# Self attention scores by query: one head's rows at a time, two heads at once in two banks, in chunks of a pair of heads

**Trace summary.** How to read it: one execution, slowest core, us unless ns; L and a number is a source line. 1 busy time by engine, 2 the same in 40 slices (tenths; PEclk the granted TensorE clock), 3 DMA queues, 4 the chain that set the end, 5 groups by cost and what they waited for, 6 DMA issues and landing times.

```text
span 111.2 us, 2270 instructions; the slowest of 8 cores (110.8 to 111.2 us)
## 1 busy us (share of the span) xinstructions
PE 100.4 (90%) x822; PEld 61.5 (55%) x827; DVE 68.6 (62%) x215; ACT 63.1 (57%) x157; POOL 40.1 (36%) x81
## 2 busy tenths in 40 slices
PE   6997999988879999999999999798999989988991
PEld 2464855435443244568999976424445457435491
DVE  0799476646799994244395367699962645826511
ACT  4165183433477877964764864887879032284170
POOL 7598789999426800002724005000000014000600
DMA  2998999400000000000000000000000000000001
GB/s 80 140 302 261 343 336 310 147 0 6 0 3 0 0 0 0 6 0 0 0 0 0 6 0 3 0 0 0 0 6 0 0 0 0 6 0 0 0 0 47
DMA packets 2314, 5.56 MB, mean 50 GB/s; under 512 B 384, under 2 KB 1152, under 8 KB 2048
## 3 DMA queue, kind: packets, MB, share of 16 engines
q1 hardware_dynamic: 2160, 5.42, 16.5%
q10 hardware_dynamic: 144, 0.01, 0.1%
HBM read 5.30 MB, written 0.13 MB: 49 GB/s over the span
## 4 chain that ended last, share of the span: by engine, by line
PE 56%; DVE 15%; POOL 12%; ACT 8%; issue 3%; DMA 2%; another core or an unknown queue 1%; DVEq 0%; ACTq 0%; POOLq 0%
PE psum L1494 8%; PE psum L1481 7%; PE psum L1617 7%; PE psum L1605 6%; PE psum L1175 4%; PE psum L1443 3%; DMA x<-tokens 2%; DVE qs_s L1061 2%; DVE qs_s L1067 2%; POOL kz_s L484 2%; POOL rstd L458 2%; PE psum L1655 2%; PE psum L1669 2%; ACT P L649 2%; POOL vp_s L484 1%
## 5 line engine op out<-in xcount | busy, mean ns | idle before, releaser
L1175 PE MATMUL psum<-busy 128*128 128x512 bf16 (+1 forms) x76 | 20.0, 361 | 1.0 <-POOL busy L486 1.0
L458 POOL TENSOR_TENSOR rstd<-veps,minus_half 128x1 f32<-128x1 f32 x10 | 5.4, 554 | 40.8 <-DVE veps L817 30.4
L721 ACT ACTIVATE P<-psum 128x512 f32<-128x512 f32 x32 | 17.6, 602 | 3.5 <-PE psum L1481 3.2
L1067 DVE TENSOR_REDUCE qs_s<-psum 128x4 bf16<-128x1024 f32 x12 | 14.2, 1223 | 0.2 <-PE psum L1443 0.2
L1481 PE MATMUL psum<-QM_s,kz_s 128*128 128x256 bf16 (+1 forms) x64 | 11.0, 274 | 0.9 <-ACT QM_s L726 0.7
L1175 PEld LDWEIGHTS psum<-busy 128*128 128x128 bf16 x76 | 8.1, 111 | 6.5 <-issue 2.6
L1443 PE MATMUL psum<-kz_s,QA_s 128*128 128x512 bf16 x29 | 9.4, 381 | 0.8 <-ACT kz_s L668 0.3
L1494 PE MATMUL psum<-P,vp_s 128*32 128x256 f32 x128 | 9.4, 388 | 0.0
L758 ACT ACTIVATE hid<-psum,later 128x256 f32<-128x256 f32 x16 | 6.7, 472 | 4.4 <-PE psum L1605 4.4
L1481 PEld LDWEIGHTS psum<-QM_s,kz_s 128*128 128x128 bf16 (+1 forms) x64 | 4.8, 97 | 7.7 <-issue 2.0
L1617 PE MATMUL psum<-w,hid 128*128 128x128 f32 x64 | 8.3, 276 | 0.0
(11 more groups left out here) (285 smaller groups left out, 201.8 us busy)
## 6 DMA issues: line engine op xcount, KB each, us to landing
w<-expert_w SPq DMA_DIRECT2D x2, 1024.0 KB, 13.1
fw<-mlp_w SPq DMA_DIRECT2D x2, 256.0 KB, 14.4
later<-weights_later SPq DMA_DIRECT2D x1, 487.0 KB, 10.6
mid<-weights_mid SPq DMA_DIRECT2D x1, 457.0 KB, 6.7
later_rows<-bias_rows_later SPq DMA_DIRECT2D x1, 456.0 KB, 8.8
late<-weights_late SPq DMA_DIRECT2D x1, 385.5 KB, 8.1
rows<-bias_rows SPq DMA_DIRECT2D x1, 256.0 KB, 6.8
early<-weights_early SPq DMA_DIRECT2D x1, 192.0 KB, 3.7
```

What stands on the lines that cost most here:

```text
L458: pool.tensor_tensor(rstd[:, kind, t:t + 1], veps[:, t:t + 1], minus_half[:, 0, 0:1], ALU.pow).then_inc(rstd_ready.sem, 1)
L721: act.activation(P[:, h:h + 2, kc, :], bank(at).rearrange("p (h s) -> p h s", h=2), ACT.Exp, scale=A["scale"]).then_inc(p_ready.sem, 1)
L1067: dve.tensor_reduce(qs[L][:, h:h + QH, 0], psum[:, 2 * t:2 * t + 2, :].rearrange("p b (h c) -> p (b h) c", c=S), AX.X, ALU.max, negate=Tru ...
L1175: pe.matmul(bank(to)[:, 0:128 * wide].rearrange("p (n c) -> p n c", c=128), busy[:, :], busy[:, :].unsqueeze(1).broadcast_to([128, wide, 1 ...
```

**Timings so far.**

- time, median of 3: 113.67 us
- the profiled execution: its own time, its span: 112.99 us, 111.2 us
- granted TensorE clock, all cores: 0.999 to 1.000
- busy: PE, DVE, ACT, POOL: 100.4, 68.6, 63.1, 40.1 us
- shares of the chain that ended last: PE, DVE, POOL, ACT: 56%, 15%, 12%, 8%
- s0: first reduction of maxima starts, last exponential ends: 32.60 us, 46.72 us
- s1: first reduction of maxima starts, last exponential ends: 72.51 us, 86.44 us

**Reference program.**

```python
# s0: Q, K, V = (8, 16, 256, 4)
scores = jnp.einsum('bhsk,bhtk->bhst', Q[..., :KPH], K) / math.sqrt(KPH)
attn = jax.nn.softmax(scores, axis=-1)
ao = jnp.einsum('bhst,bhtv->bhsv', attn, V)
...
# s1: head r*4+k reads key head k
qkt = jnp.einsum('brkqa,bkca->brkqc', q5, k) / scale
attn = jax.nn.softmax(qkt, axis=-1)
s = jnp.einsum('brkqc,bkca->brkqa', attn, v)
```

**Patch.** By-query matmuls read one head's W partitions alone instead of 128, and write 256 columns instead of 512. The two heads of a pair are issued in turn, on different partitions and into different banks; each bank then holds one head for both halves of the queries. Reductions, transposes and copies of maxima go by pairs of heads (in the first quarter the reductions go by single heads), by-key scores read only a pair's rows in all quarters, and the copies are shared out anew between ACT and DVE. The order on PE and the banks of the by-key scores change with that. Fillers of x1 and s1 are fewer: 4, 6 and 4 left out in x1, 28 to 20, 4, 4, and 8 to 4 in s1 (a filler of 4 is one matmul of 512 columns).

```diff
-        def pair_bank(L, pair):
-            return SELF_M if SELF[L]["HB"] == QH else (SELF_M, SELF_Q[2])[pair]
+        def pair_maxima(L, q, pair):
+            at, first = (SELF_Q[2], 0) if L == "s1" and (q, pair) == (0, 1) else (SELF_M, pair * S if L == "s1" else 0)
+            return bankb(at)[pair_rows(L, pair), first:first + S]
+        def pair_queries(L, q, pair):
+            return QM[L][pair_rows(L, pair), (QH * q + 2 * pair) // SELF[L]["HB"], :]
+        def by_query_bank(pair, i):
+            return 2 * pair + i
         def score_step(q, u):
-            n = 4 * q + u
-            kc, pair = (u % 2, u // 2) if q == 0 else (u // 2, u % 2)
-            return kc, pair, SELF_S[n % 2] if n < LATE_S else (2, 3, *SELF_S)[(n - LATE_S) % 4]
-        def maxima_done(q, t):
-            return T * (q + 1) + t + 1
+            return u % 2, u // 2, BY_KEY[4 * q + u]
+        def maxima_done(q, pair):
+            return QH + 2 * (q - 1) + pair + 1
...
-        LATE_S = 10
+        BY_KEY = (4, 5) * 4 + (1, 4, 5, 1, 2, 3, 4, 5)
         SELF_K, SELF_Q = {"s0": (6, 4), "s1": (4, 1)}, (3, 5, 6)
-        SELF_S, SELF_M = (4, 5), 7
+        SELF_M = 7
         SELF_O, SELF_OQ, SELF_OT = (6, 0), (1, 2, 3), (7, 4)
...
-                def pair_with_maxima(pair):
-                    act.wait_ge(maxT_filled.sem, maxT_filled.at(L, pair + 1))
-                    act.copy(*queries_with_maxima(L, 0, pair)).then_inc(maxT_ready.sem, 1)
-                pair_with_maxima(0)
+                def pair_with_maxima(q, pair):
+                    act.wait_ge(maxT_filled.sem, maxT_filled.at(L, 2 * q + pair + 1))
+                    act.copy(pair_queries(L, q, pair), pair_maxima(L, q, pair)).then_inc(maxT_ready.sem, 1)
                 probabilities(0, 0, 1)
-                pair_with_maxima(1)
+                pair_with_maxima(0, 1)
                 probabilities(0, 1, 3)
-                act.wait_ge(maxT_filled.sem, maxT_filled.at(L, 3))
-                act.copy(*queries_with_maxima(L, 1)).then_inc(maxT_ready.sem, 1)
+                pair_with_maxima(1, 0)
                 probabilities(0, 3, 4)
-                for q in range(1, 4):
+                pair_with_maxima(1, 1)
+                probabilities(1, 0, 2)
+                pair_with_maxima(2, 0)
+                probabilities(1, 2, 3)
+                pair_with_maxima(2, 1)
+                probabilities(1, 3, 4)
+                for q in range(2, 4):
                     probabilities(q, 0, 4)
...
-                def queries_with_their_maxima(q):
-                    dve.wait_ge(maxT_filled.sem, maxT_filled.at(L, q + 2))
-                    dve.tensor_copy(*queries_with_maxima(L, q)).then_inc(maxT_ready.sem, 1)
+                def pair_with_maxima(q, pair):
+                    dve.wait_ge(maxT_filled.sem, maxT_filled.at(L, 2 * q + pair + 1))
+                    dve.tensor_copy(pair_queries(L, q, pair), pair_maxima(L, q, pair)).then_inc(maxT_ready.sem, 1)
+                by_head = qs[L][:, :, 0].rearrange("p (t h) -> p h t", t=T)
+                for h in range(QH):
+                    dve.wait_ge(a_filled.sem, a_filled.at(L, h + 1))
+                    dve.tensor_reduce(by_head[:, h, :], bank(by_query_bank(h // 2, h % 2)).rearrange("p (t c) -> p t c", c=S), AX.X,
+                                      ALU.max, negate=True).then_inc(max_ready.sem, 1)
+                    if h == 2:
+                        pair_with_maxima(0, 0)
+                for q in range(1, 4):
+                    for pair in range(2):
+                        dve.wait_ge(a_filled.sem, a_filled.at(L, maxima_done(q, pair)))
+                        h = QH * q + 2 * pair
+                        dve.tensor_reduce(by_head[:, h:h + 2, :], psum[:, 2 * pair:2 * pair + 2, :].rearrange("p b (t c) -> p b t c", c=S), AX.X,
+                                          ALU.max, negate=True).then_inc(max_ready.sem, 1)
                 for pair in range(2):
-                    for t in range(T):
-                        dve.wait_ge(a_filled.sem, a_filled.at(L, T * pair + t + 1))
-                        h = t * H + 2 * pair
-                        dve.tensor_reduce(qs[L][:, h:h + 2, 0], bank(2 * t + pair).rearrange("p (h c) -> p h c", c=S), AX.X,
-                                          ALU.max, negate=True).then_inc(max_ready.sem, 1)
-                for q in range(1, 4):
-                    for t in range(T):
-                        dve.wait_ge(a_filled.sem, a_filled.at(L, maxima_done(q, t)))
-                        h = t * H + QH * q
-                        dve.tensor_reduce(qs[L][:, h:h + QH, 0], psum[:, 2 * t:2 * t + 2, :].rearrange("p b (h c) -> p (b h) c", c=S), AX.X,
-                                          ALU.max, negate=True).then_inc(max_ready.sem, 1)
-                        if (q, t) == (3, 0):
-                            queries_with_their_maxima(2)
-                queries_with_their_maxima(3)
+                    pair_with_maxima(3, pair)
...
-                keep_busy(6, OUT[1])
                 if L == "x0":
+                    keep_busy(6, OUT[1])
...
                 transposed_maxima(1)
-                keep_busy(4, OB[0])
+                if L == "x0":
+                    keep_busy(4, OB[0])
...
-                keep_busy(28)
+                keep_busy(28 if L == "s0" else 20)
...
-                def scores_by_query(q, t, pairs=(0, 1)):
-                    for pair in pairs:
-                        if q == 1:
-                            pe.wait_ge(max_ready.sem, max_ready.at(L, T * pair + t + 1))
-                        elif q:
-                            pe.wait_ge(max_ready.sem, max_ready.at(L, maxima_done(q - 1, t)))
-                        h = QH * q + 2 * pair
-                        ins = pe.matmul(bank(2 * t + pair), QA[L][:, h // HB, t * 128:t * 128 + 128],
-                                        kz[L][:, h % kv:h % kv + 2, :].rearrange("p h s -> p (h s)"), start=True, stop=True)
-                    if q == 0 or pair == 1:
-                        ins.then_inc(a_filled.sem, 1)
-                def pair_with_maxima(pair):
-                    pe.wait_ge(max_ready.sem, max_ready.at(L, T * pair + T))
-                    of = pair_rows(L, pair)
+                def scores_by_query(q, pair, heads=(0, 1)):
                     for t in range(T):
-                        h = t * H + 2 * pair
-                        ins = pe.transpose(bankb(pair_bank(L, pair))[of, t * 128:t * 128 + 128], qs[L][:, h:h + 2, :], identb[:, :])
-                    ins.then_inc(maxT_filled.sem, 1)
-                def with_maxima(q):
-                    pe.wait_ge(max_ready.sem, max_ready.at(L, maxima_done(q, T - 1)))
-                    pe.wait_ge(maxT_ready.sem, maxT_ready.at(L, q + 1))
-                    n = QG // 4
-                    for g in range(n):
-                        for t in range(T):
-                            h = t * H + (n * q + g) * HB
-                            ins = pe.transpose(bankb(SELF_M)[:, g * S + t * 128:g * S + t * 128 + 128], qs[L][:, h:h + HB, :], identb[:, :])
+                        for i in heads:
+                            h = QH * q + 2 * pair + i
+                            of = row_group(L, h)
+                            ins = pe.matmul(bank(by_query_bank(pair, i))[:, t * S:t * S + S], QA[L][of, h // HB, t * 128:t * 128 + 128],
+                                            kz[L][of, h % kv, :], start=True, stop=True)
+                            if t == T - 1 and (q == 0 or i == 1):
+                                ins.then_inc(a_filled.sem, 1)
+                def next_by_query(q, pair):
+                    pe.wait_ge(max_ready.sem, max_ready.at(L, 2 * pair + 2 if q == 1 else maxima_done(q - 1, pair)))
+                    scores_by_query(q, pair)
+                def pair_with_maxima(q, pair):
+                    n = 2 * q + pair
+                    pe.wait_ge(max_ready.sem, max_ready.at(L, maxima_done(q, pair) if q else 2 * pair + 2))
+                    held = n - 1 if L == "s0" and n != 6 else n
+                    if q and held:
+                        pe.wait_ge(maxT_ready.sem, maxT_ready.at(L, held))
+                    to = pair_maxima(L, q, pair)
+                    for t in range(T):
+                        h = t * H + QH * q + 2 * pair
+                        ins = pe.transpose(to[:, t * 128:t * 128 + 128], qs[L][:, h:h + 2, :], identb[:, :])
                     ins.then_inc(maxT_filled.sem, 1)
                 def scores_by_key(q, u):
                     kc, pair, at = score_step(q, u)
                     n = 4 * q + u
-                    of = pair_rows(L, pair) if q == 0 else slice(0, 128)
-                    if q == 0 and u % 2 == 0:
-                        pe.wait_ge(maxT_ready.sem, maxT_ready.at(L, pair + 1))
-                    elif u == 0:
-                        pe.wait_ge(maxT_ready.sem, maxT_ready.at(L, q + 2))
-                    if n in (LATE_S, LATE_S + 1):
```

(142 more changed lines are left out.)

**Estimate beforehand.** The prediction took the end of each self attention to follow the last maxima, reduced on DVE without a gap. Gains of 1.4, 0.9 and 0.2 us sum to 2.5, taken as 2.3 for waits of finer chunks: 111.4 us, range 110.4 to 112.8.

**After the run.** Run time went up by 4.7%.

The changed kernel takes 119.3 us (median of 4 runs, 118.53 to 120.68) against 113.66 us before: a ratio of 1.047, with a 95% interval of 1.042 to 1.053. The forecast was 111.4 us. Any of the kernels here has executions in which the cores of one die show a lower granted clock than the other's and the time is longer; the ratios leave such executions out.

A forecast was written before the change was run, and what follows sets the result against it.

The forecast's parts named there:

- The forecast that the clock holds: Whole kernel: the summed gain of 2.5 us held no term for a clock fall; chance of faster 0.90.
- 1.7 us less PE work: Each self attention: by-query matmuls of two heads in the time of one save some 1.7 us of PE.
- The way to the other side: From the second self attention on: fewer ones let the clock fall, matmuls double, about 115 us; chance of slower 0.06.
- Two heads in the time of one: Both self attentions: matmuls on separate groups of 32 partitions run at once, some 1.7 us less PE work each.
- The eight matmuls of the cross attention: Cross attention: eight of 256 fp32 columns take 0.71 us, against 2.0 us on 128 partitions, showing they run at once.
- The order and the chunks in the first attention: First self attention: gain of 0.9 us, 0.1 us of it at the start; more transposes give back 0.4 us of PE work.
- The second attention and the fillers: Second self attention: value products end 1.4 us sooner, the first head starting 0.3 us earlier without the filler.
- The maxima of the fourth quarter's first pair: Second self attention: by-key scores of the third quarter wait for these maxima, which come at 80.85 us.
- the ninth exponential: Second self attention: starts near 81.3 instead of 81.92 us and loses the 0.30 us gap behind it.
- the last exponential: Second self attention: ends at 85.4 instead of 86.44 us.
- the value products behind it: End of the second self attention: with PE less behind, the last value products end 1.4 us sooner.
- The last part of the kernel: Second cross attention: fillers left out, 0.26 us each and mostly in waits, give 0.2 us.

**Why the prediction was wrong.**

**The main cause.** The kernel got slower, 113.66 to 119.3 us, because the granted clock of TensorE falls to half in the first self attention, for 14 to 17 us on every core; the stage grows from 17.08 us to between 22.3 and 23.9 us. With the split, the new order and the chunks kept, all fillers (matmuls of ones whose result isn't read) put back in the later stages and five more of them in the first attention, the clock held and the kernel took 113.64 us. What lets the clock fall is that by-query matmuls keep fewer rows of the array at work: with all 128 rows for them in that attention, the new order unchanged, no core fell there and the kernel took 115.0 us, and in the kernel before, half the rows for them alone made five of eight cores fall and gave 116.5 us, with PE as busy up to the fall as before (3.92 and 3.97 us). With both heads in turn on 64 rows in the changed kernel, PE was even busier up to the fall (4.49 us) than in the same stretch with all rows (4.40 us), and five of eight cores fell (117.1 us).

**The forecast that the clock holds.** The prediction counted 1.7 us less PE work in each attention, and its sum had no term for what fewer rows and less work do to the clock in the first one: there the clock was put at full speed without a reason. This is the step that failed. The runs showed in its place a clock of 0.50 for 14 to 17 us and a stage 5.2 to 6.8 us longer than before. Nor does PE's busy share warn of it: in the changed kernel PE is busy 4.00 of 4.00 us in stretch after stretch at a clock of 0.50, and the clock doesn't return until about 3 us before the stage ends.

**The way to the other side.** The prediction named a fall of the clock as the strongest way to be slower, about 115 us, but gave it a chance of 6% and put it down to the fillers left out from the second self attention on. The kind of event was right, place, cause and size were not: the fall comes earlier, in the first attention, and putting all those fillers back left it in place (120.4 us). They may still matter for the second attention: with them left out, three of eight cores fell for 3.4 us in it when the first attention read all rows, and five when it read 64, while in the two runs with the fillers put back none did. That was not isolated, as none fell there in the changed kernel itself.

**Two heads in the time of one.** Matmuls on separate partitions do run at once, as forecast from the cross attention. At full clock four by-query matmuls take 0.39 us from start to end, and 0.61 us on 128 rows; PE is busy with them for 3.23 us in the first attention instead of 4.87 us with all rows, 1.6 us less where 1.7 were forecast. But the stage gains only 0.92 us of it (18.13 us with all rows, 17.21 us split, both at full clock).

**A term left out: changes between kinds of matmul.** Four matmuls of 256 columns on 32 rows hold the next one, on 128 rows, off for 0.32 us and not 0.21, and four on 128 rows hold one on 64 off for 0.54 and not 0.43. So each change of the rows in use costs about 0.11 us of PE, whether or not matmuls run at once. The eight matmuls of the cross attention, from which the forecast was drawn, follow one another without such a change. Between the first by-query matmul and the output projection the kernel before changes the rows or columns in use 24 times and the changed kernel 36 times. That is some 1.3 us more PE work, an estimate (12 x 0.11), and not all of it on the path. The Trainium skill, "TensorEngine Tiling (Array Packing)", section "Key Properties", states that a change of tiling mode drains the engine; the trace agrees, with these 0.11 us.

**The order and the chunks in the first attention.** The forecast was a gain of 0.9 us, 0.1 of it from an earlier start. At full clock the stage is 17.21 us, 0.13 longer than before, and the start didn't move (4.05 us behind the first key in both kernels). With all rows read, the new order with its finer chunks, extra transposes and 34 changes of kind instead of 24 costs 1.05 us (18.13 against 17.08 us); reductions then wait for PE, 0.71 us ahead of one of them. The split gives back 0.92 us. A single reduction is as long as before, as forecast, but with the waits they take 10.39 us from first to last, not 9.94. The 1.05 us are no fixed price of the order: with both heads in turn on the same 64 rows the stage took 16.85 us on the cores that kept their clock, 0.36 us less than with two heads at once on 32 rows. There by-key matmuls on the other 64 partitions run at once with the by-query ones, and the kind changes 29 times and not 36; which of the two makes the difference was not isolated.

**The second attention and the fillers.** The direction was right and the size was off. The stage is 0.56 us shorter and its lead 0.10 us, where 1.4 us in all were forecast; the start came 0.1 us earlier, not 0.3. The maxima of the fourth quarter's first pair came 8.70 us behind the first reduction, as forecast (8.65). But the ninth exponential, which waits for them, started 0.79 us behind them and not 0.45. So the last exponential came 0.4 us sooner and not 1.0, and the value products behind it gained 0.2 us and not 0.4. The last part of the kernel, with fewer fillers in the second cross attention, is 0.24 us shorter, as forecast (0.2). Even with the clock at 1.0 throughout, the stages sum to +0.13 - 0.10 - 0.56 - 0.24 = -0.77 us, about 112.9 us and not 111.4. No run had this clock on all cores with all those fillers left out, so this last sum is worked out and not measured.

**What to carry to other kernels.**

Where a change lets matmuls read fewer partitions, ask what it does to the granted clock before counting the time it saves, even if PE stays as busy: here a split worth 0.9 us cost 5.1 to 6.7 us (22.3 to 23.9 us for the stage against 17.2 at full clock). Look at the clock by stretches on every core, as one core that falls sets the time. If the clock is the trouble, a few full matmuls in PE's own gaps can hold it (five here), but count their price and that of finer chunks, since at full clock the whole change came out even (113.64 against 113.64 us). Count the changes of the rows in use as well (0.11 us each here). Where matmuls of several kinds alternate, also try both heads in turn on 64 rows before two at once on 32: at full clock that stage was the shorter one here (16.85 against 17.21 us), though it lost the clock on five of eight cores too.

**What the runs showed of the hardware.**

- The clock can stay at half for 14 to 17 us with PE busy without a break (4.00 of 4.00 us at 0.50).
- Rows at work count: by-query matmuls on 128, 64 and 32 rows in the first attention let none, five and all of the eight cores fall there (same order; the last two also have matmuls running at once; with 32 rows and the fillers of the later stages put back it was seven of eight). Up to the fall PE was busy 4.49 us of 5.20 with 64 rows on a core that fell, and 4.40 us with 128 on one that didn't. The Trainium skill, "TensorE: Matmul & The Clock Gate", section "What's actually happening", states that the gate follows how busy the PE has been recently; by the profile's busy time these traces don't agree.
- Near the edge it differs between cores that run the same instructions: with two matmuls of ones more in the first attention, core 6 kept its clock with 5.27 us of PE work around the first reduction, and core 7 lost it with 5.26 us.
- Matmuls of different kinds on different 64 partitions run at once (by-key at 38.55 us and by-query at 38.56 us on one core), and where only that was made possible, in the kernel before with half the rows for its by-query matmuls, the first attention was 0.34 us shorter on cores that kept their clock (16.74 against 17.08 us).
- A change of the number of rows between two matmuls costs about 0.11 us at full clock: four of 256 columns on 128 rows hold a matmul on 64 rows off for 0.54 us, not 0.43, and four on 32 rows, two at once, hold one on 128 off for 0.32 us, not 0.21.
